# One comparison for the marks of the two best experts, and the last sequence's last sum in halves

### Which function is being tuned?

```python
x = x + _layernorm(_L0_attn_ref(_layernorm(x), ...))
x = x + _layernorm(_L0_ffn_ref(_layernorm(x), ...))
x = x + _layernorm(_L1_attn_ref(_layernorm(x), ...))
x = x + _layernorm(_L1_ffn_ref(_layernorm(x), ...))

# choice of experts in the first mixture
router_logits = x_flat @ w_router
top_vals, top_idx = jax.lax.top_k(router_logits, 2)
probs = jax.nn.softmax(top_vals, axis=-1)
# choice of experts in the second
scores = jax.nn.sigmoid((xt @ gate.T).astype(jnp.float32))
_, sel = jax.lax.top_k(scores + expert_bias[None, :], 2)
```

### Which lines change?

`top_two` takes the whole table of marks and writes the marks of both choices and all four row tiles in one VectorE comparison of two broadcast operands, in both mixtures. For the last sequence's "Q" alone, the first two row tiles get their statistics, negated mean and reciprocal root as soon as the first bank is written, and the other two when the second is; ScalarE and the sum wait for the half that they need. The centred rows of that sequence move to another place in `quad_mem`. In the sum of rows, the first half's adds stand on VectorE behind the second half's statistics.

```diff
@@ -372,6 +372,7 @@
              "negated offset_done norm_on_act centred router_in top_done ranked slots_done blocks_known combined mid_used silu1 dt_abs dt_max "
              "steps1 decays1 drives1 scan1 y1 comb1 blocks_done drive_done").split())
 
+        LAST_SUM = ("seen", "Q", LAST)
         ROOT = numbers(ORDER, "stat", "xn", "sq", "seen")
         VAR = numbers(ORDER, "stat", "seen")
         SQ = numbers(ORDER, "sq")
@@ -421,6 +422,9 @@
             if layer == "N":
 
                 return accs[g][:, t, :]
+            if g == LAST:
+
+                return quad_mem[:, 5 * WIDE + t * D:5 * WIDE + (t + 1) * D]
 
             return quad_mem[:, g % 2 * HE + t * D:g % 2 * HE + (t + 1) * D]
 
@@ -935,9 +939,12 @@
 
                     layer = piece[1]
                     st = stats_of(root_of(piece))
-                    e.wait_ge(negated, NEGATED[root_of(piece)] + 1)
+                    if root_of(piece) != LAST_SUM:
+                        e.wait_ge(negated, NEGATED[root_of(piece)] + 1)
                     for t in range(TILES):
                         rows = centred_rows(piece, t)
+                        if root_of(piece) == LAST_SUM:
+                            e.wait_ge(negated, NEGATED[LAST_SUM] + 1 + t // 2)
                         if layer in "ME":
                             e.activation(rows, rows, ACT.Identity, bias=st[:, t, 10:11]).then_inc(centred, 1)
                         else:
@@ -1047,13 +1054,14 @@
                             op0=ALU.mult, op1=ALU.add)
                         ins.then_inc(conv_tap if s < TAPS - 1 else read[b], 1)
 
-            def mean_var(piece, sources):
+            def mean_var(piece, sources, first=0):
+
                 st = stats_of(piece)
-                for t, src in enumerate(sources):
+                for t, src in enumerate(sources, first):
                     e.bn_stats(st[:, t, 0:6], src).then_inc(chain, 1)
-                steps[0] += TILES
+                steps[0] += len(sources)
                 e.wait_ge(chain, steps[0])
-                for t in range(TILES):
+                for t in range(first, first + len(sources)):
                     ins = e.bn_aggr(st[:, t, 6:8], st[:, t, 0:6])
                 ins.then_inc(var_done, 1)
 
@@ -1070,13 +1078,11 @@
                 for t in range(TILES):
                     e.wait_ge(chain, steps[0] + t + 1)
                     e.max_index(ids[:, t, :], r[:, t, 3, :], r[:, t, 0, :]).then_inc(chain, 1)
-                for t in range(TILES):
-                    e.wait_ge(chain, steps[0] + TILES + t + 1)
-                    for n in range(2):
-                        e.tensor_scalar(hot(t, n), const("expert_ids"), ids[:, t, n:n + 1], None,
-                                        ALU.is_equal).then_inc(chain, 1)
-                steps[0] += 4 * TILES
+                steps[0] += 2 * TILES
                 e.wait_ge(chain, steps[0])
+                after(e.tensor_tensor(hot, const("expert_ids").unsqueeze(1).unsqueeze(1).to_broadcast([P, 2, TILES, EXPERTS]),
+                                      ids[:, :, 0:2].rearrange("p t n -> p n t").unsqueeze(3)
+                                      .to_broadcast([P, 2, TILES, EXPERTS]), ALU.is_equal))
 
             e.wait_ge(neg_a_exp, 1)
             e.tensor_scalar(neg_a[:, :], neg_a[:, :], -1.0, None, ALU.mult).then_inc(neg_a_done, 1)
@@ -1205,20 +1211,27 @@
                         sources = [accs[g][:, t, :] for t in range(TILES)]
                     else:
                         for half in range(2):
+                            if piece == LAST_SUM and half:
+
+                                mean_var(piece, [banks[use[layer, g, 0][0]][:, t * D:(t + 1) * D] for t in range(2)])
+                                e.wait_ge(var_done, VAR[piece] + 1)
+                                st = stats_of(piece)
+                                e.tensor_scalar(st[:, 0:2, 10], st[:, 0:2, 6], -1.0, None, ALU.mult).then_inc(negated, 1)
                             wait_written(e, layer, g, half)
                         sources = [banks[use[layer, g, t // 2][0]][:, t % 2 * D:(t % 2 + 1) * D]
                                    for t in range(TILES)]
-                    mean_var(piece, sources)
+                    first = 2 if piece == LAST_SUM else 0
+                    mean_var(piece, sources[first:], first)
                     if layer in "MENQ" + ACT_NORMS:
                         st = stats_of(piece)
-                        e.wait_ge(var_done, VAR[piece] + 1)
-                        e.tensor_scalar(st[:, :, 10], st[:, :, 6], -1.0, None, ALU.mult).then_inc(negated, 1)
+                        e.wait_ge(var_done, VAR[piece] + 1 + first // 2)
+                        e.tensor_scalar(st[:, first:, 10], st[:, first:, 6], -1.0, None, ALU.mult).then_inc(negated, 1)
                 elif kind == "add":
                     layer = piece[1]
                     st = stats_of(root_of(piece))
-                    e.wait_ge(root_done, ROOT[root_of(piece)] + 1)
                     for t in range(TILES):
                         row = X[:, tile_of(g, t), :]
+                        e.wait_ge(root_done, ROOT[root_of(piece)] + 1 + (t // 2 if root_of(piece) == LAST_SUM else 0))
                         if layer in "ME":
                             e.wait_ge(centred, CENTRED[piece] + t + 1)
                         elif t % 2:
@@ -1233,7 +1246,7 @@
                     e.tensor_copy(r[:, :, 0, :], psum[:, 0:TILES * EXPERTS].rearrange("p (t e) -> p t e", t=TILES)
                                   ).then_inc(free, 1)
                     wait_read(e, "route0", g)
-                    top_two(r, ids, lambda t, n: sort[g // 2]["hot"][:, n, g % 2 * TILES + t, :])
+                    top_two(r, ids, sort[g // 2]["hot"][:, :, g % 2 * TILES:(g % 2 + 1) * TILES, :])
                     e.tensor_tensor(r[:, :, 4, 0], r[:, :, 3, 1], r[:, :, 3, 0], ALU.subtract).then_inc(router_in, 1)
                     e.wait_ge(act_chain, 2 * N_SEQ + g + 1)
                     e.tensor_scalar(r[:, :, 4, 2], r[:, :, 4, 1], 1.0, None, ALU.add).then_inc(chain, 1)
@@ -1331,7 +1344,7 @@
                                     .to_broadcast([P, TILES, EXPERTS]), ALU.add).then_inc(chain, 1)
                     steps[0] += 1
                     e.wait_ge(chain, steps[0])
-                    top_two(r, ids, lambda t, n: r[:, t, 1 + n, :])
+                    top_two(r, ids, r[:, :, 1:3, :].rearrange("p t n e -> p n t e"))
                     e.tensor_tensor(r[:, :, 1, :], r[:, :, 1, :], r[:, :, 2, :], ALU.add).then_inc(chain, 1)
                     steps[0] += 1
                     e.wait_ge(chain, steps[0])
@@ -1379,17 +1392,22 @@
                         e.tensor_tensor(st[:, :, 11], st[:, :, 10], first[:, :, 8], ALU.mult).then_inc(mean_square, 1)
                         e.wait_ge(mean_square, 2 * g + 2)
                         e.tensor_scalar(st[:, :, 9], st[:, :, 11], 1.0, EPS, ALU.mult, ALU.add).then_inc(root_half, 1)
-                    else:
+                    if kind != "xn":
                         src, scale = (7, 1.0) if piece in VAR else (10, 1.0 / D)
-                        if piece in VAR:
-                            e.wait_ge(var_done, VAR[piece] + 1)
-                        else:
-                            e.wait_ge(squared, TILES * (SQ[piece] + 1))
-                        e.tensor_scalar(st[:, :, 9], st[:, :, src], scale, EPS, ALU.mult, ALU.add).then_inc(root_half, 1)
-                    if ROOT[piece] == 0:
-                        e.wait_ge(load["consts"], 16)
-                    e.wait_ge(root_half, ROOT[piece] + 1)
-                    e.tensor_tensor(st[:, :, 8], st[:, :, 9], const("minus_half"), ALU.pow).then_inc(root_done, 1)
+
+                    for half, rows in enumerate([slice(0, 2), slice(2, 4)] if piece == LAST_SUM else [slice(0, TILES)]):
+                        if kind != "xn":
+                            if piece in VAR:
+                                e.wait_ge(var_done, VAR[piece] + 1 + half)
+                            else:
+                                e.wait_ge(squared, TILES * (SQ[piece] + 1))
+                            e.tensor_scalar(st[:, rows, 9], st[:, rows, src], scale, EPS, ALU.mult, ALU.add
+                                            ).then_inc(root_half, 1)
+                        if ROOT[piece] == 0:
+                            e.wait_ge(load["consts"], 16)
+                        e.wait_ge(root_half, ROOT[piece] + 1 + half)
+                        e.tensor_tensor(st[:, rows, 8], st[:, rows, 9], const("minus_half")[:, rows], ALU.pow
+                                        ).then_inc(root_done, 1)
                     if piece in OFFSET:
                         e.wait_ge(root_done, ROOT[piece] + 1)
                         e.wait_ge(negated, NEGATED[piece] + 1)
```

### What does the profiler show before the change?

How to read it: one execution, slowest core, us unless ns; L and a number is a source line. 1 busy time by engine, 2 the same in 40 slices (tenths; PEclk the granted TensorE clock), 3 DMA queues, 4 the chain that set the end, 5 groups by cost and what they waited for, 6 DMA issues and landing times.

```text
span 1130.6 us, 20755 instructions
## 1 busy us (share of the span) xinstructions
PE 956.6 (85%) x8005; PEld 594.8 (53%) x8012; DVE 723.2 (64%) x1511; ACT 489.2 (43%) x884; POOL 335.1 (30%) x383
## 2 busy tenths in 40 slices
PE   4899999899989999979999999967984667946764
PEld 3455555555555556556666557756653423424342
DVE  2698789768986898931324434325468677787655
ACT  2554644464536444521232214324776237772222
POOL 2717064524563345510001241263002511001010
PEclk9999999899989999979999999988997678976787
DMA  8211034502200114121000025553110120010221
GB/s 308 82 30 48 7 93 144 166 3 68 77 21 28 53 58 126 53 93 71 0 1 1 20 84 145 164 177 107 43 38 23 57 75 1 31 63 1 94 76 37
DMA packets 57920, 78.15 MB, mean 69 GB/s; under 512 B 17345, under 2 KB 41409, under 8 KB 57185
## 3 DMA queue, kind: packets, MB, share of 16 engines
q1 hardware_dynamic: 54128, 66.84, 18.2%
q0 software_dynamic: 3504, 9.97, 3.1%
q10 hardware_dynamic: 192, 0.03, 0.0%
HBM read 57.60 MB, written 18.68 MB: 67 GB/s over the span
## 4 chain that ended last, share of the span: by engine, by line
PE 48%; DVE 20%; issue 8%; POOL 8%; ACT 6%; SPq 5%; DMA 5%; DVEq 0%; POOLq 0%; ACTq 0%
PE bank L456 29%; PE bank L680 4%; PE dots_mem L623 4%; DVE area L1045 3%; POOL sorted_rows L1449 2%; SPq L1521 2%; PE bank L472 2%; PE bank L544 2%; PE dots_mem L538 2%; DVE quad_mem L1349 2%; DVE stats L1053 2%; POOL w_in L1463 2%; DVE area L1317 2%; PE bank L556 1%; SPq L1503 1%
## 5 line engine op out<-in xcount | busy, mean ns | idle before, releaser
L456 PE MATMUL bank<-hT,w_in 128*128 128x512 f32 x576 | 265.0, 604 | 12.2 <-DVE rowB L1045 8.1
L1045 DVE SCALAR_TENSOR_TENSOR area<-bank,params,area 128x511 f32<-128x511 f32 (+2 forms) x213 | 157.8, 741 | 38.1 <-ACT area L775 37.1
L456 PEld LDWEIGHTS bank<-hT,w_in 128*128 128x128 f32 x576 | 105.3, 192 | 125.7 <-issue 107.9
L1045 DVE SCALAR_TENSOR_TENSOR rowB<-bank,params,rowB 128x511 f32<-128x511 f32 (+2 forms) x192 | 142.1, 740 | 43.5 <-ACT rowB L775 43.2
L1388 POOL TENSOR_SCALAR stats<-stats 128x4 f32<-128x4 f32 x36 | 8.9, 248 | 464.2 <-DVE stats L1057 425.3
L1402 POOL TENSOR_TENSOR area<-area,consts 128x512 f32<-128x512 f32 x64 | 83.4, 1303 | 185.4 <-DMA area<-cum_rows 185.4
L680 PE MATMUL bank<-w_in,quad_mem 128*128 x368 | 93.2, 394 | 3.6 <-issue 3.1
L775 ACT ACTIVATE rowB<-bank,params 128x512 f32<-128x512 f32 x64 | 49.7, 776 | 103.1 <-PE bank L456 103.1
L456 PE MATMUL bank<-quad_mem,XN 128*128 128x512 bf16 x121 | 43.0, 494 | 52.0 <-DVE quad_mem L1349 51.5
L775 ACT ACTIVATE area<-bank,params 128x512 f32<-128x512 f32 x71 | 55.1, 776 | 63.5 <-PE bank L456 63.2
L1194 DVE TENSOR_TENSOR area<-bank,area 128x512 f32<-128x512 f32 x32 | 22.1, 691 | 93.9 <-PE bank L456 88.8
(11 more groups left out here) (216 smaller groups left out, 1729.7 us busy)
## 6 DMA issues: line engine op xcount, KB each, us to landing
area<-cum_rows SPq DMA_DIRECT2D x128, 128.0 KB, 3.0
sorted_rows<-quad_mem SPq DMA_DIRECT2D x2, 2944.0 KB, 16.0
quad_mem<-sorted_rows SPq DMA_DIRECT2D x22, 256.0 KB, 3.7
expert_rows<-quad_mem SPq DMA_DIRECT2D x22, 256.0 KB, 2.3
w_in<-in_w_in SPq DMA_DIRECT2D x9, 512.0 KB, 7.7
y_mem<-score_rows SPq DMA_DIRECT2D x6, 512.0 KB, 3.8
wide<-score_rows SPq DMA_DIRECT2D x5, 512.0 KB, 4.8
w_in<-score_rows SPq DMA_DIRECT2D x5, 512.0 KB, 4.6
```

Source lines behind the costliest of these rows:

```text
L456: ins = e.matmul(psum[:, cols], lhsT, rhs, start=(i == 0), stop=(i == len(pairs) - 1))
L1045: ins = e.scalar_tensor_tensor(out=dst[:, s:SEQ], in0=banks[b][:, 0:SEQ - s], scalar=w(TAPS - 1 - s), in1=dst[:, s:SEQ], op0=ALU.mult, op1 ...
```

### How fast was the old version?

| | before |
|---|---|
| median of 3 runs | 1138.04 us (1131.86 to 1139.68) |
| profiled execution: its own time | 1132.41 us |
| profiled execution: span | 1130.6 us |
| mean granted TensorE clock | 0.925 |
| TensorE matmuls, busy | 956.6 us (85%) |
| VectorE, busy | 723.2 us (64%) |
| ScalarE, busy | 489.2 us (43%) |
| GpSimd, busy | 335.1 us (30%) |
| chain that ended last | TensorE 48%, VectorE 20%, issue 8%, GpSimd 8%, ScalarE 6% |

### Faster or slower?

The kernel now needs 0.7% less time.

| kernel | median | executions | ratio to before, 95% interval |
|---|---|---|---|
| before, measured beside the change | 1138.04 us (1131.86 to 1140.42) | 7 | |
| after | 1128.07 us (1124.87 to 1130.84) | 7 | 0.993 (0.9901 to 0.9959) |
| before, measured beside the first four experiments | 1133.89 us (1128.1 to 1145.15) | 35 | |
| after, once more, beside the experiments | 1130.95 us (1125.63 to 1134.4) | 12 | 0.9974 (0.9955 to 0.9994) |

The change makes the kernel faster, by 0.7% in the first comparison and by 0.3% in the second; the two intervals have little in common. In the first comparison the medians alone stand at 0.991; the ratio in the table is 0.993. The slowest execution of the 35, 1145.15 us, was in a slower state and is left out of the ratios. The profiled execution of after took 1129.22 us (span 1127.4 us), that of before 1132.41 us.

A forecast was written before the change was run, and what follows sets the result against it. It took every link behind the last matmul to bound the end, and routers to count only where TensorE waits: 1.7 us from the tail plus 1.3 us from the marks, 1138.0 - 3.0 = 1135.0 us, between 1129.5 and 1139.5.

The forecast's parts named there:

- VectorE's saving in a router: Eight routers: one 64-element comparison of about 0.26 us replaces eight of 1.15 us, some 0.8 us less VectorE time each.
- The routers of the first mixture: First mixture: 0.8 us back behind the second sequence's router, 0.17 us each at first, third and fourth; 1.3 us together.
- In the second mixture nothing is gained: Second mixture's routers: the matmul that takes the marks shows no wait, so the one comparison gains nothing.
- The tail: Behind the last matmul every link counts: halves save 0.71 + 0.19 + 0.83 = 1.7 us, nothing for root or stores.
- the strongest way to a slower end: TensorE's clock: mean grant 0.92 instead of 0.925 makes 957 us of matmuls about 5 us longer, for 1140 us.

The follow-up runs named there:

- the first four experiments: Against before: new comparison alone 0.996; last sum by halves alone 1.0004; new comparison in the second mixture alone 0.9971; whole change once more 0.9974.

### Why was the prediction right, and where its steps failed?

The forecast was 1135.0 us, 3.0 us less than before, in a range of 1129.5 to 1139.5 us and within 1%. The kernel came out at a ratio of 0.993 (0.9901 to 0.9959), and at 0.9974 (0.9955 to 0.9994), which is 2.9 us, when it was measured again. The direction is right. The first median, 1128.07 us, lies 1.4 us below the range; the ratio 0.993 on 1138.04 us gives 1130.1 us, just inside. The 3.0 us lie inside the second interval and outside the first, and they were put together from steps of which several were wrong: the two mixtures were put too low and the tail too high. That the total came near the repeat's 2.9 us is in part luck.

The main cause of the gain is the one comparison in place of eight, and not the halves of the last sum: with the comparison alone the kernel measured 0.996 (0.9937 to 0.9982), with the halves alone 1.0004 (0.9983 to 1.0025). The traces agree. From the first router of the first mixture to the last router of the second, the five kernels with the new comparison in one mixture or both took 498.0 to 500.3 us, the three without it 502.5 to 508.4 us, in one profiled execution each. How much of this is waits and how much TensorE's clock is taken up below and stays in part open.

**VectorE's saving in a router: right.** 0.8 us was forecast. One comparison of 64 elements takes 0.23 us where eight took 1.15 us, and it starts only when the last index search has ended. The Trainium skill, "VectorE: DVE Perf Modes", section "Rules for kernel authors", says to cut the number of chained operations rather than the semaphores between them; the trace agrees, with eight operations of 8 elements at 1.15 us against one of 64 at 0.23 us.

**The routers of the first mixture: right in kind, too small.** The prediction took TensorE's shown wait as the most that can come back: 0.17 us at the first, third and fourth sequence, 0.8 us at the second. In the four traces with the new comparison there, the time from one router to the next fell by 0.44, 0.8 and 0.44 us (the 0.8 us as forecast), and that from the last router to the end of its scatter by 0.6 to 1.0 us: 2.3 to 2.7 us, where 1.3 us was forecast. Two readings failed. The shown wait is counted from a modelled end of the matmul before it: the kernel before has

```profile
586.78 1.89 PE L623 MATMUL dots_mem<-down_mem,area 128*128 128x256 f32 x8
588.84 1.99 PE L623 MATMUL dots_mem<-down_mem,area 128*128 128x256 f32 x8 [0.17 <-DVE area L1194]
```

so the second eight start 2.06 us behind the first eight, while after runs all sixteen in 3.62 us, which leaves 3.62 - 1.89 = 1.73 us for the later eight: 0.33 us less, and not 0.17 us. And at the fourth sequence ScalarE, working in order, waits for the router too before it serves TensorE's next product:

```profile
717.15 0.21 ACT L951 ACTIVATE route<-route 128x4 f32<-128x4 f32 x1 [1.82 <-DVE route L1237]
717.27 0.58 ACT L960 ACTIVATE quad_mem<-bank 128x512 f32<-128x512 f32 x1
```

In after this wait is 1.32 us, not 1.82 us.

**"In the second mixture nothing is gained": wrong.** This term of the sum was put at nothing. It was read from one of four routers, the last sequence's, where TensorE has other work. At the second sequence's router TensorE waited 1.46 us for VectorE and waits 0.65 us now; with the new comparison in the first mixture alone the 1.46 us are back. That is 0.8 us more.

**The tail: the links were right, the end was not.** The prediction counted 1.7 us from fewer statistics, aggregates and adds behind the last matmul, and held that every link of the last sum counts for the end of the span. The last add did come 1.8 us sooner. But GpSimd ends the span: its closing DRAIN, an instruction that an engine runs when its program closes, lasts beyond its last root, and the span ends 5.8 us behind that root's end, before and after. So only what moves the root counts: 1123.80 + 1.01 - 1121.59 = 3.22 us from the last statistics' start to the root's end before, 1120.79 + 0.79 - 1119.39 = 2.19 us after, 1.0 us in all. The adds were off the path. With the last root moved from GpSimd to VectorE, as a reciprocal of the same two columns without the square root, the DRAIN was over early and the span ended 5.7 us behind the last statistics' start, in place of 8.0 us. The line that showed GpSimd's part in before:

```profile
1123.80 1.01 POOL L1392 TENSOR_TENSOR stats<-stats,consts 128x4 f32<-128x4 f32 x1
```

By the closing part's view of before, SyncE had its store landed and its own DRAIN done 1.7 us ahead of the end at 1130.6 us:

```profile
L144 SPq DRAIN  x1: 7/7/7, 1128.9 to 1128.9; - x1
```

**The sum.** By these rows the change takes 2.3 to 2.7 us from the first mixture, 0.8 us from the second and 1.0 us from the tail: 4.1 to 4.5 us, against the 3.0 us forecast. That agrees with the measured 2.9 us (0.7 to 5.1 us by the second interval) and is just below the lower end, 4.7 us, of the first interval. Of the first mixture's part, the last 0.6 to 1.0 us does not get past the wait for the scattered rows, as the clock takes it back there (below); without it the sum is some 3.5 us.

**What TensorE's clock adds, and what stays open.** The clock was named as the strongest way to a slower end, at about 5 us for a mean grant lower by 0.005. Its size was right, and it went with most of the scatter. Over 57 executions of the kernel before, on two chips, time and mean granted clock go together with a correlation of -0.80, and a straight line through them gives 0.91 us for each 0.001 of clock, so 4.6 us for 0.005; at 1128.1 us the clock was 0.929, at 1140.24 us 0.922. A fit with one common slope over the executions of five kernels on one chip puts them, at equal clock, at 2.2 us below before for the whole change, 2.4 us for the comparison alone, 0.2 us above for the halves alone and 0.9 us above for the comparison in the second mixture alone, each with a standard error of 0.6 to 0.7 us. On the other chip the same fit puts the comparison in the first mixture alone at 3.6 us below and the halves with the last root on VectorE at 0.9 us below, with 0.7 and 0.8 us. The clock is in part an effect of the kernel, so this is a reading and no proof. It puts the 3 us measured with the second mixture's comparison alone (0.9971) on the clock of those executions, and it sees neither the 0.8 us nor the 1.0 us that the traces show for the second mixture and the tail.

Some of the gain is given back to the clock. Behind the first mixture's last scatter TensorE stands idle for 8 us, waiting for rows. Before:

```profile
750.36 1.11 PE L671 MATMUL bank<-consts,quad_mem 128*128 128x128 f32 x4 [8.04 <-DMA quad_mem<-sorted_rows]
...
756.51 1.89 PE L680 MATMUL bank<-w_in,quad_mem 128*128 x8
...
758.24 1.04 PE L671 MATMUL bank<-consts,quad_mem 128*128 128x128 f32 x8
```

After:

```profile
746.01 1.97 PE L675 MATMUL bank<-consts,quad_mem 128*128 128x128 f32 x8 [7.79 <-DMA quad_mem<-sorted_rows]
...
753.02 2.42 PE L684 MATMUL bank<-w_in,quad_mem 128*128 x8
...
755.28 1.04 PE L675 MATMUL bank<-consts,quad_mem 128*128 128x128 f32 x8
```

The restart comes 4.35 us sooner, the later group only 3.5 us: the granted clock of 738 to 760 us is 0.77 before and 0.69 with the new comparison in the first mixture alone. The eight matmuls at 758.24 us before, and at 755.28 us after, come 7.9 and 9.3 us behind the restart. In all four traces with the new comparison in the first mixture the clock of 738 to 760 us is 0.69 and these matmuls come 9.0 to 9.3 us behind the restart, in all four without it 0.77 and 7.8 to 8.6 us. Counted from the start of the last router they come no sooner than in the other kernels: 43.6 to 44.2 us with the comparison there, 43.2 to 46.4 us without it, 43.3 us in before. So the 0.6 to 1.0 us that the last router gives is lost again here. The Trainium skill, "TensorE: Matmul & The Clock Gate", section "What's actually happening", says that "the default state is throttled, and activity releases the throttle"; these rows agree, with eight 128x128 matmuls in 1.97 us right behind the idle 7.79 us and the same eight in 1.04 us at 755.28 us, when TensorE had been at work again.

Between the second and the third router of the second mixture the clock gives something to the change. That it takes the second mixture's comparison to get a better clock there was tried and fell: with the first mixture's comparison alone the 32 matmuls took 7.57 us, and 9.22 us in the profiled execution of before. But the rival that the new comparison in either mixture does it was left untested, and it fits all eight traces. From the start of one router (its MAX8) to that of the next it took 70.16 us in each of the three kernels without the comparison, at a granted clock of 0.77, and 67.2 to 67.6 us in the five with it in one mixture or both, at 0.81 to 0.82. In before these starts are at 977.32 and 1047.48 us, with the first mixture's comparison alone at 977.49 and 1045.09 us.

These 2.6 to 3.0 us hold the second mixture's 0.8 us where its routers were changed. Such a gain, had once by either comparison, would make either alone measure as much as both (0.9971, 0.9971 and 0.996), but this is argued and not shown: one profiled execution stands for each kernel. In the stretch just before, from the first to the second router of the second mixture, the four kernels with the first mixture's comparison took 76.2 to 76.4 us at a granted clock of 0.81 and the other four 75.1 to 75.7 us at 0.84, so some of it is lost there.

Why the two comparisons of the whole change differ by 5 us was not settled. The seven executions of the first had a mean grant of 0.927 to 0.930, the twelve of the second 0.918 to 0.931, with means of 0.929 and 0.926; by the line above 0.003 is 2.7 us.

### What carries over to other kernels?

Look for what ends the span behind the last store: an engine's closing DRAIN can outlast its last operation by microseconds, as GpSimd's did here, and then only work that moves that instruction shortens the kernel. Read every occurrence of a stage before saying that nothing waits there, and compare starts rather than the idle time shown, whose zero is a modelled end. A gain of some 4 us in 1130 is smaller than the spread from one execution to the next (12 us here, which goes with TensorE's granted clock), so it has to be read in the trace part by part, and its time taken over many executions.

### What did the hardware show?

GpSimd's closing DRAIN takes 6.40 to 7.46 us from its issue, and the span ended 5.8 us behind the end of GpSimd's last operation in all seven traces in which that operation was in the tail. The DRAINs of TensorE, ScalarE and VectorE in before also last, 2.59, 1.59 and 1.29 us from their issue, but they end within 0.1 us of their engine's last operation; SyncE's takes 7 ns.

The Trainium skill, "VectorE: DVE Perf Modes", section "The DRAIN you can't avoid", tells of DRAINs of some 12 ns on all five engines at the start and end of a program; SyncE's 7 ns is of that size, the other four are not, and here the measurement decides.

GpSimd's power of 128x4 elements took 1.01 us and of 128x2 elements 0.70 and 0.79 us, so halving the columns takes only 0.2 to 0.3 us off it.
